# Gated two-layer block: VectorE instead of GpSimd sums the expert parts of the last six tiles

## The chip, the cores and the metric

One core of one Trainium2 chip. The time is device time in microseconds (us) of one launch of the whole kernel; lower is better. The kernel before took 240.04 us, the median of three runs (240.0 to 241.31).

## The reference

The input x has 32 x 64 rows of 128 values. Four residual blocks run one after the other on it; only the second is touched.

```python
x = x + tanh(g_xattn[0]) * attention0(ctx, ctx, layernorm(x))   # softplus weights, 16 heads
x = x + tanh(g_ffn[0])   * experts(layernorm(x))                # the block that is changed
x = x + tanh(g_xattn[1]) * attention1(layernorm(x), ctx, ctx)   # softmax, norm, W1/W2, norm
x = x + tanh(g_ffn[1])   * fp4_ffn(layernorm(x))                # 4-bit quantised gated FFN

def experts(x):                      # 8 experts of 128 x 128, top 2 of 8
    logits = x @ gate_w.T
    w, sel = top_k(logits, 2)
    w_full = scatter(softmax(w), sel)          # zero for six of the eight experts
    return einsum('ne,ned->nd', w_full, einsum('nc,edc->ned', x, expert_w))
```

All eight expert products are computed for each row, each is weighted (by zero for six of them), and the eight are summed and added to x.

## The kernel before

The 2048 rows are 16 tiles of 128 rows; x stays on the chip in `x_all`. There are two passes. Pass 1 does attention 0 and the experts, pass 2 attention 1 and the FFN. `step1(s)` and `step2(s)` are written for each engine: a step works at several tiles at once, each at another stage (`tile(s + 2)`, `tile(s - 1)`). A step is a generator whose `yield` numbers are places, and `woven` merges step s of pass 1 with step s - 17 of pass 2 in the order of these places. So the order on each engine is fixed by hand, and the engines meet by semaphores alone. From s = 9 to 16 steps of both passes run woven; from s = 17 on pass 2 is alone.

The eight experts of tile t: PE makes four products into M0 (L686) and four into M1 (L731). GpSimd makes the weights `wf` (L370 to L385) from the gate's top two. VectorE adds the weighted experts 0 to 3 to `x_all` one by one (`expert`, L937), expert 0 at the end of step t (L1083, behind a wait for `wf`), the others in step t + 1. ScalarE writes the weighted experts 4 to 7 to `part` (L531) in step t + 1. GpSimd then sums them in pairs to `psum3` (L390), sums the pairs (L392) and adds the sum to `x_all` (L402), also in step t + 1, which finishes x2 (signal `x2_ready`). `part` and `psum3` have two slots, by t % 2.

x2 of a tile is read late: its statistics on VectorE (L1153, through `row_stats`, recorded as L969) come eight steps later, `x2b` on GpSimd (L439) more.

Names of pass 2 that the steps below use, in the order of the work on a tile:
- *soft* (VectorE L1123): scores of attention 1 with the mask, into `sm`, and their row maximum. It is the first instruction of step2, so it stands right behind the end of the pass-1 step before.
- *pr* (ScalarE L645): the exponentials. Behind it in ScalarE's queue come *q2s* (L656), *prT* (L569), *zh* (L486, the last norm of a tile two steps on), and *xh* (L486 too).
- xh leads through PE (L785), ScalarE *xxT* (L591), PE (L800), ScalarE *hid* (L614) and PE (L830) to z; VectorE takes its statistics and ends the step with *mvR* (L1198 and twice L975).
- *lnR* (GpSimd L450, L452, L454): the scales and shifts of three norms in one go, made from mvR, read by zh and xh.
- *zg* and *x3* (GpSimd L465, L469): the result of attention 1 added to x; its statistics follow on VectorE.
- *vq* (GpSimd L363): quantised input of the FFN, transposed on PE (L826), which stands ahead of the L830 of another tile in PE's queue.
- *th* (ScalarE L651): the FFN's tanh; its first use needs a table load. *ha* (VectorE L1149) reads it.

soft of tile j runs at the start of step s = j + 13 and the three sums of tile t in step t + 1, so the sums of tile 11 to 15 belong to the steps whose successors begin with soft of tile 0 to 4.

Of the kernel before, what the change touches and what calls it, by code (L numbers as in the profile page):

```python
# [10 lines left out]
ALU = mybir.AluOpType  # L11
# [66 lines left out]
pv_ready den_ready rden_ready o_ready x1_ready  # L78
logits_ready moe0_ready moe1_ready max_ready idx_ready eq_ready e2_ready u2_ready u_ready d_ready rtop_ready wf_ready sumA part_ready pairs_ready four_ready x2_ready
wq_steps wq_abs wq_q1 wq_q wq_ready wqT_ready wqT_saved  # L80
# [7 lines left out]
def flamingo_block(nc, x, ctx, ctxT, keys, values, masks, gains_in, bias, gateT_in, expertT, W1, W2, cols, rows,  # L88
                   ffn_w, out):
    es = ExitStack()  # L90
    with es:
# [9 lines left out]
        sig = {n: sem(n) for n in SIGNALS}  # L101
# [121 lines left out]
        def tile(t):  # L223

            return [(t, t % 2)] if 0 <= t < TILES else []
# [10 lines left out]
        def freed(eng, s, t, slots):  # L236

            if from_(t, slots):
                eng.wait_ge(s, t - slots + 1)
# [3 lines left out]
        FIRST2, LAST2 = -8, TILES - 1 + 3  # L243
        AHEAD = 17
        WEIGHTS = -2
        CONSTS = 5 + E + 2
# [66 lines left out]
        def _(pool):  # L313
# [52 lines left out]
            def step1(s):  # L366
# [21 lines left out]
                for t, p in tile(s - 1):  # L388
                    pool.wait_ge(sig["part_ready"], t + 1)
                    pool.tensor_tensor(psum3[:, p, 0:2, :], part[:, p, 0:2, :], part[:, p, 2:4, :], ALU.add).then_inc(sig["pairs_ready"], 1)  # L390
                    pool.wait_ge(sig["pairs_ready"], t + 1)
                    pool.tensor_tensor(psum3[:, p, 2, :], psum3[:, p, 0, :], psum3[:, p, 1, :], ALU.add).then_inc(sig["four_ready"], 1)  # L392
                yield 0.88
# [5 lines left out]
                for t, p in tile(s - 1):  # L399
                    pool.wait_ge(sig["four_ready"], t + 1)  # L400
                    pool.wait_ge(sig["sumA"], 4 * t + 4)
                    pool.tensor_tensor(x_all[:, t, :], x_all[:, t, :], psum3[:, p, 2, :], ALU.add).then_inc(sig["x2_ready"], 1)  # L402
                yield 2.0
# [9 lines left out]
            def step2(s):  # L413
# [21 lines left out]
                for t, p in tile(s + 3):  # L435
                    if at(t, 0):
                        pool.wait_ge(sig["gains_ready"], 2)
                    freed(pool, sig["x3_ready"], t, 2)
                    pool.tensor_tensor(x2b[:, p, :], x_all[:, t, :], tbeta[:], ALU.add).then_inc(sig["x2b_ready"], 1)  # L439
                yield 0.67  # L440
# [34 lines left out]
        def _(act):  # L475
# [13 lines left out]
            def step1(s):  # L489
# [36 lines left out]
                for t, p in tile(s - 1):  # L526
                    act.wait_ge(sig["wf_ready"], t + 1)
                    act.wait_ge(sig["moe1_ready"], t + 1)
                    freed(act, sig["pairs_ready"], t, 2)
                    for e in range(DVE_E, E):  # L530
                        last = act.activation(part[:, p, e - DVE_E, :], M1[:, (e - 4) * D:(e - 3) * D], ACT.Copy, scale=wf[:, p, e:e + 1])  # L531
                    last.then_inc(sig["part_ready"], 1)
# [318 lines left out]
        def _(dve):  # L851
# [115 lines left out]
            def row_stats(row, slot, src, ready, t, done_s):  # L967
                dve.wait_ge(sig[ready], t + 1)
                dve.bn_stats(st[1][:, slot, row, :], src).then_inc(sig[done_s], 1)  # L969
# [8 lines left out]
            def step1(s):  # L978
# [106 lines left out]
                for t, p in tile(s + 2):  # L1085
                    dve.wait_ge(sig["x1_ready"], t + 1)
                    dve.bn_stats(st[0][:, p, 1, :], x_all[:, t, :]).then_inc(sig["statsX"], 1)
                yield 2.0
                if at(s, SETUP + 2):
# [26 lines left out]
            def step2(s):  # L1116
# [35 lines left out]
                for t, p in tile(s + 8):  # L1152
                    row_stats(1, p, x_all[:, t, :], "x2_ready", t, "statsA")  # L1153
                yield 0.30
# [92 lines left out]
```

## Time and profile before

| what | value |
|---|---|
| median of three runs | 240.04 us |
| profiled execution, its own time | 240.22 us |
| its span, first to last instruction | 238.4 us |
| granted TensorE clock, mean | 0.966 |
| busy: PE, VectorE (DVE) | 186.8 us, 198.9 us |
| busy: ScalarE (ACT), GpSimd (POOL) | 173.0 us, 171.8 us |

The times below are us from the start of the span. DVE is VectorE, ACT ScalarE, POOL GpSimd, PE the matrix engine TensorE. A number in brackets behind a row of a timeline is the time that the engine stood idle before it, with the instruction that ended the wait. L12 is line 12 of the kernel before. The granted clock is given as a share of 2.4 GHz.

### The profile page before, as it was taken

How to read it: one execution, taken by the hardware profiler on the slowest of the kernel's cores; microseconds unless marked ns; L12 is line 12 of the kernel's file. 1: busy time of each engine (PE TensorE's matmuls, PEld its weight loads, DVE VectorE, ACT ScalarE, POOL GpSimd, SP SyncE). 2: the span in 40 equal slices, each digit the busy share in tenths (PEclk: the TensorE clock that was granted, in tenths of full speed). 3: DMA queues.
4: the chain of work that ended last, by engine and by line, in shares of the span. 5: the costliest groups of instructions: out<-in, count | busy, mean ns of one | idle time of the engine just before them, and what ended most of it. 6: DMA issues, size and time to landing. Idle time of an engine off the chain costs nothing.

```text
span 238.4 us, 4890 instructions
## 1 busy us (share of the span) xinstructions
PE 186.8 (78%) x1019; PEld 136.3 (57%) x1019; DVE 198.9 (83%) x810; ACT 173.0 (73%) x504; POOL 171.8 (72%) x416
## 2 busy tenths in 40 slices
PE   0684968789999999978676667888888888768563
PEld 0573756567776777656343354666666666555352
DVE  5388999999998999997556579999999999898870
ACT  4693588479998788766587878888887887765541
POOL 3205134487789777999979889999988999899511
PEclk9999799999999999999799979999999999997997
DMA  6998998700000000000000000000000000000000
GB/s 176 342 353 273 329 303 276 245 1 3 0 0 5 0 0 1 4 0 0 1 0 4 1 0 0 12 15 11 11 14 15 11 10 6 12 12 11 22 14 22
DMA packets 11148, 15.00 MB, mean 63 GB/s; under 512 B 1520, under 2 KB 6128, under 8 KB 10992
## 3 DMA queue, kind: packets, MB, share of 16 engines
q1 hardware_dynamic: 10688, 14.65, 19.0%
q8 instruction: 9, 0.15, 0.3%
q14 instruction: 19, 0.16, 0.2%
q10 hardware_dynamic: 432, 0.05, 0.1%
HBM read 13.65 MB, written 1.05 MB: 62 GB/s over the span
## 4 chain that ended last, share of the span: by engine, by line
DVE 25%; POOL 24%; PE 23%; issue 17%; ACT 8%; POOLq 1%; DMA 1%; DVEq 0%; ACTq 0%
PE Y L674 5%; POOL lnR L452 5%; PE S L666 4%; DVE y L942 3%; PE M L731 2%; PE S L800 2%; DVE x_all L937 2%; PE M L686 2%; POOL lnR L450 2%; ACT xxT L591 2%; POOL top L375 2%; DVE w L1062 2%; PE S L830 2%; POOL psum L390 1%; PE S L785 1%
## 5 line engine op out<-in xcount | busy, mean ns | idle before, releaser
L674 PE MATMUL Y<-vblk,w 128*128 128x72 f32 x256 | 34.7, 280 | 3.3 <-DVE w L1062 3.0
L666 PE MATMUL S<-qexp,kexp 128*128 128x128 f32 (+1 forms) x128 | 31.3, 373 | 5.7 <-ACT qexp L503 3.8
L674 PEld LDWEIGHTS Y<-vblk,w 128*128 128x128 f32 x256 | 31.1, 193 | 5.8 <-DVE w L1062 5.7
L666 PEld LDWEIGHTS S<-qexp,kexp 128*128 128x128 f32 x128 | 25.7, 217 | 14.9 <-issue 8.6
L942 DVE SCALAR_TENSOR_TENSOR y<-S,kneg,rab 128x256 f32<-128x256 f32 x64 | 23.6, 410 | 4.7 <-PE S L666 4.2
L937 DVE SCALAR_TENSOR_TENSOR x_all<-M,wf,x_all 128x128 f32<-128x128 f32 x64 | 21.8, 340 | 4.1 <-POOL wf L385 3.6
L545 ACT ACTIVATE ex<-y 128x768 f32<-128x768 f32 x16 | 13.5, 843 | 10.8 <-DVE y L942 5.5
L452 POOL TENSOR_TENSOR lnR<-lnR,neghalf 128x3 f32<-128x3 f32 x20 | 17.3, 866 | 1.6
L686 PE MATMUL M<-weT,xT 128*128 128x512 f32 x32 | 16.7, 603 | 2.2 <-DVE x_all L937 2.1
L531 ACT ACTIVATE part<-M,wf 128x128 f32<-128x128 f32 x64 | 18.2, 367 | 0.3
L503 ACT ACTIVATE qexp<-S 32x128 f32<-32x128 f32 x64 | 17.0, 266 | 1.2 <-PE S L703 0.6
L363 POOL TENSOR_TENSOR hq<-hn,hs 128x352 f32<-128x352 f32 x16 | 12.5, 783 | 7.3 <-DVE hn L902 7.3
L731 PE MATMUL M<-weT,xT 128*128 128x512 f32 x32 | 17.3, 625 | 0.0
L969 DVE BATCH_NORM_STATS2 st<-S 128x6 f32<-128x128 f32 x32 | 8.7, 273 | 10.2 <-PE S L830 8.1
L840 PE MATMUL Y<-guT,xqT 128*128 128x352 f32 x32 | 14.8, 547 | 1.2 <-ACT xqT L628 1.1
L549 ACT ACTIVATE ex<-ex 128x768 f32<-128x768 f32 x16 | 13.5, 843 | 0.5
L343 POOL TENSOR_TENSOR ln<-mv,eps 128x1 f32<-128x1 f32 x16 | 3.1, 192 | 14.7 <-DVE mv L1003 14.6
L768 PE MATMUL M<-downT,hqT 128*128 128x128 f32 x96 | 13.5, 276 | 0.0
L523 ACT ACTIVATE q<-x_all,lnQ 128x128 f32<-128x128 f32 x16 | 7.7, 483 | 7.3 <-POOL lnQ L360 7.2
L591 ACT ACTIVATE xxT<-S,betab,cols_s 128x128 f32<-128x128 f32 x16 | 7.3, 458 | 7.6 <-PE S L785 7.6
L486 ACT ACTIVATE zh<-S,lnR 128x128 f32<-128x128 f32 x16 | 7.3, 458 | 7.6 <-POOL lnR L454 7.5
L761 PE MATMUL M<-guT,xqT 128*128 128x352 f32 x32 | 12.8, 483 | 0.0
(167 smaller groups left out, 634.4 us busy)
## 6 DMA issues: line engine op xcount, KB each, us to landing
vblk<-in_values SPq DMA_DIRECT2D x16, 288.0 KB, 4.1
kexp<-in_keys SPq DMA_DIRECT2D x16, 256.0 KB, 4.0
kT_all<-in_ctxT SPq DMA_DIRECT2D x1, 1024.0 KB, 8.7
out_x<-out_s SPq DMA_DIRECT2D x16, 64.0 KB, 1.5
x_all<-in_x SPq DMA_DIRECT2D x1, 768.0 KB, 8.2
w<-in_ffn_w SPq DMA_DIRECT2D x1, 576.0 KB, 7.1
weT<-in_expertT SPq DMA_DIRECT2D x1, 512.0 KB, 6.0
x_all<-in_x SPq DMA_DIRECT2D x1, 192.0 KB, 3.9
```

Of the source, the lines that this page charges most:

```text
L452: pool.tensor_tensor(norms[:, :, 2], norms[:, :, 1], neghalf[:, 0:3], ALU.pow).then_inc(sig["rstd2"], 1)
L503: last = act.activation(qexp[GW * g:GW * g + GW, p, g, :], S[GW * g:GW * g + GW, 2, 0:P], ACT.Copy, scale=float(HD) ** -0.5)
L531: last = act.activation(part[:, p, e - DVE_E, :], M1[:, (e - 4) * D:(e - 3) * D], ACT.Copy, scale=wf[:, p, e:e + 1])
L545: act.activation(ex[:, p], y[:, p], ACT.Exp).then_inc(sig["exp_done"], 1)
L549: act.activation(ex[:, p], ex[:, p], ACT.Ln, bias=1.0).then_inc(sig["ln_done"], 1)
L666: mm = pe.matmul(S[:, b, c0:c0 + G * n], kexp[:, t, 2 * b + half, :], qexp[:, p, :, SEQ * b + q0:SEQ * b + q0 + n], start=True, stop=True)
L674: mm = pe.matmul(Y[:, c], w[:, p, half, g, :], vblk[:, t, half, g, :], start=(half == 0), stop=(half == 1), skip_group_check=True)
L686: pe.matmul(M0[:, :], xT[:, p, :], weT[:, 0:4, :].rearrange("p e d -> p (e d)"), start=True, stop=True)\
L731: pe.matmul(M1[:, :], xT[:, p, :], weT[:, 4:8, :].rearrange("p e d -> p (e d)"), start=True, stop=True)\
L840: pe.matmul(Y[:, 0:FF], xqT[:, p, :], guT[:, 0, :], start=True, stop=True).then_inc(sig["gate_ready"], 1)
L937: dve.scalar_tensor_tensor(out=x_all[:, t, :], in0=M0[:, e * D:(e + 1) * D], scalar=wf[:, p, e:e + 1], in1=x_all[:, t, :], op0=ALU.mult, o ...
L942: return dve.scalar_tensor_tensor(out=y[:, p, 2 * c0:2 * c0 + 2 * G * n].rearrange("p (g b q) -> p g b q", g=G, b=2)[:, :, b, :], in0=S[:, ...
```

## The change

For tiles 10 to 15 (`LATE = 10`) the three adds leave GpSimd and stand in VectorE's step1, at its end, with new signals `pairs_late`, `four_late` and `x2_late`; tiles 0 to 9 stay as they were. The waits of the other engines are moved to the new signals accordingly.

```diff
--- before.py
+++ after.py
@@ -76,7 +76,7 @@
 q_ready xn_ready normT_ready queryT_ready qexp_saved xT_saved
 scores_ready y0_ready y1_ready exp_done ln_done w_ready
 pv_ready den_ready rden_ready o_ready x1_ready
-logits_ready moe0_ready moe1_ready max_ready idx_ready eq_ready e2_ready u2_ready u_ready d_ready rtop_ready wf_ready sumA part_ready pairs_ready four_ready x2_ready
+logits_ready moe0_ready moe1_ready max_ready idx_ready eq_ready e2_ready u2_ready u_ready d_ready rtop_ready wf_ready sumA part_ready pairs_ready four_ready pairs_late four_late x2_late x2_ready
 wq_steps wq_abs wq_q1 wq_q wq_ready wqT_ready wqT_saved
 q2_ready q2T_ready q2T_saved sc2_ready sm_ready pr_ready prT_ready prT_saved vatt_ready epsB_ready mvR_ready q2s_ready
 xh_ready xhT_ready xxT_saved hid_ready hid_saved z_ready zh_ready zg_ready x2b_ready x3_ready
@@ -242,6 +242,7 @@
         SETUP = -5
         FIRST2, LAST2 = -8, TILES - 1 + 3
         AHEAD = 17
+        LATE = 10
         WEIGHTS = -2
         CONSTS = 5 + E + 2
         QPARTS = ((0, 1), (1, 4), (4, TILES))
@@ -386,10 +387,11 @@
                         .then_inc(sig["wf_ready"], 1)
                 yield 0.88
                 for t, p in tile(s - 1):
-                    pool.wait_ge(sig["part_ready"], t + 1)
-                    pool.tensor_tensor(psum3[:, p, 0:2, :], part[:, p, 0:2, :], part[:, p, 2:4, :], ALU.add).then_inc(sig["pairs_ready"], 1)
-                    pool.wait_ge(sig["pairs_ready"], t + 1)
-                    pool.tensor_tensor(psum3[:, p, 2, :], psum3[:, p, 0, :], psum3[:, p, 1, :], ALU.add).then_inc(sig["four_ready"], 1)
+                    if t < LATE:
+                        pool.wait_ge(sig["part_ready"], t + 1)
+                        pool.tensor_tensor(psum3[:, p, 0:2, :], part[:, p, 0:2, :], part[:, p, 2:4, :], ALU.add).then_inc(sig["pairs_ready"], 1)
+                        pool.wait_ge(sig["pairs_ready"], t + 1)
+                        pool.tensor_tensor(psum3[:, p, 2, :], psum3[:, p, 0, :], psum3[:, p, 1, :], ALU.add).then_inc(sig["four_ready"], 1)
                 yield 0.88
                 for t, p in tile(s + 2):
                     freed(pool, sig["xn_ready"], t, 2)
@@ -397,9 +399,10 @@
                     row_norm(mv[0], ln[0], p, 1, t, "ve1", "rstd1", "nmr1")
                 yield 1.00
                 for t, p in tile(s - 1):
-                    pool.wait_ge(sig["four_ready"], t + 1)
-                    pool.wait_ge(sig["sumA"], 4 * t + 4)
-                    pool.tensor_tensor(x_all[:, t, :], x_all[:, t, :], psum3[:, p, 2, :], ALU.add).then_inc(sig["x2_ready"], 1)
+                    if t < LATE:
+                        pool.wait_ge(sig["four_ready"], t + 1)
+                        pool.wait_ge(sig["sumA"], 4 * t + 4)
+                        pool.tensor_tensor(x_all[:, t, :], x_all[:, t, :], psum3[:, p, 2, :], ALU.add).then_inc(sig["x2_ready"], 1)
                 yield 2.0
                 if SETUP <= s < SETUP + len(QPARTS):
                     query_part(s - SETUP)
@@ -436,6 +439,8 @@
                     if at(t, 0):
                         pool.wait_ge(sig["gains_ready"], 2)
                     freed(pool, sig["x3_ready"], t, 2)
+                    if t >= LATE:
+                        pool.wait_ge(sig["x2_late"], t - LATE + 1)
                     pool.tensor_tensor(x2b[:, p, :], x_all[:, t, :], tbeta[:], ALU.add).then_inc(sig["x2b_ready"], 1)
                 yield 0.67
                 if round_of(s) is not None:
@@ -526,7 +531,10 @@
                 for t, p in tile(s - 1):
                     act.wait_ge(sig["wf_ready"], t + 1)
                     act.wait_ge(sig["moe1_ready"], t + 1)
-                    freed(act, sig["pairs_ready"], t, 2)
+                    if t < LATE + 2:
+                        freed(act, sig["pairs_ready"], t, 2)
+                    else:
+                        act.wait_ge(sig["pairs_late"], t - LATE - 1)
                     for e in range(DVE_E, E):
                         last = act.activation(part[:, p, e - DVE_E, :], M1[:, (e - 4) * D:(e - 3) * D], ACT.Copy, scale=wf[:, p, e:e + 1])
                     last.then_inc(sig["part_ready"], 1)
@@ -1085,6 +1093,18 @@
                 for t, p in tile(s + 2):
                     dve.wait_ge(sig["x1_ready"], t + 1)
                     dve.bn_stats(st[0][:, p, 1, :], x_all[:, t, :]).then_inc(sig["statsX"], 1)
+                yield 1.00
+                for t, p in tile(s - 1):
+                    if t >= LATE:
+                        dve.wait_ge(sig["part_ready"], t + 1)
+                        if t < LATE + 2:
+                            dve.wait_ge(sig["x2_ready"], t - 1)
+                        dve.tensor_tensor(psum3[:, p, 0:2, :], part[:, p, 0:2, :], part[:, p, 2:4, :], ALU.add).then_inc(sig["pairs_late"], 1)
+                        dve.wait_ge(sig["pairs_late"], t - LATE + 1)
+                        dve.tensor_tensor(psum3[:, p, 2, :], psum3[:, p, 0, :], psum3[:, p, 1, :], ALU.add).then_inc(sig["four_late"], 1)
+                        dve.wait_ge(sig["four_late"], t - LATE + 1)
+                        dve.wait_ge(sig["sumA"], 4 * t + 4)
+                        dve.tensor_tensor(x_all[:, t, :], x_all[:, t, :], psum3[:, p, 2, :], ALU.add).then_inc(sig["x2_late"], 1)
                 yield 2.0
                 if at(s, SETUP + 2):
                     query_stats(2)
@@ -1150,7 +1170,11 @@
                         .then_inc(sig["a_ready"], 1)
                 yield 0.28
                 for t, p in tile(s + 8):
-                    row_stats(1, p, x_all[:, t, :], "x2_ready", t, "statsA")
+                    if t < LATE:
+                        dve.wait_ge(sig["x2_ready"], t + 1)
+                    else:
+                        dve.wait_ge(sig["x2_late"], t - LATE + 1)
+                    dve.bn_stats(st[1][:, p, 1, :], x_all[:, t, :]).then_inc(sig["statsA"], 1)
                 yield 0.30
                 for t, p in tile(s):
                     dve.wait_ge(sig["a_ready"], t + 1)
```

On VectorE, at the end of step 16 and the start of step 17 (mvR, then soft of tile 4), there stood before (psum is `psum3`, S and T are PSUM banks, `st` holds statistics):

```order
L969 BN_STATS st<-S 128x6 [waits z_ready]
L1198 TENSOR_SCALAR mvR<-soft 128x1 [waits nmr2,pr_ready]
L975 BN_AGGR mvR<-st 128x2 [waits nmr2,statsB]
L975 BN_AGGR mvR<-st 128x2 [waits nmr2,statsC]
L1123 ISA sm,soft<-T,same_batch 128x128 [waits pr_ready,sc2_ready]
```

and now the three adds of tile 15 stand between them:

```order
L977 BN_STATS st<-S 128x6 [waits z_ready]
L1222 TENSOR_SCALAR mvR<-soft 128x1 [waits nmr2,pr_ready]
L983 BN_AGGR mvR<-st 128x2 [waits nmr2,statsB]
L983 BN_AGGR mvR<-st 128x2 [waits nmr2,statsC]
L1102 TENSOR_TENSOR psum<-part 128x256 [waits part_ready]
L1104 TENSOR_TENSOR psum<-psum 128x128 [waits pairs_late]
L1107 TENSOR_TENSOR x_all<-x_all,psum 128x128 [waits sumA,four_late]
L1143 ISA sm,soft<-T,same_batch 128x128 [waits pr_ready,sc2_ready]
```

The same three rows stand in front of soft of tiles 0 to 3, behind expert 0 and the statistics of x1 (where there are any); for tile 10 nothing of soft stands behind them yet.

On GpSimd, in step 15 (lnR, then the sums of tile 14, zg and x3 of pass 2, then what leads to vq), there stood before:

```order
L450 TENSOR_TENSOR lnR<-mvR 128x3x2 [waits mvB,mvC,mvA,epsB_ready,xh_ready,q2_ready]
L452 TENSOR_TENSOR lnR<-lnR,neghalf 128x3 [waits ve2]
L454 TENSOR_TENSOR lnR<-lnR 128x3 [waits rstd2]
L390 TENSOR_TENSOR psum<-part 128x256 [waits part_ready]
L392 TENSOR_TENSOR psum<-psum 128x128 [waits pairs_ready]
L465 TENSOR_TENSOR zg<-zh,tgamma 128x128 [waits zh_ready]
L469 TENSOR_TENSOR x_all<-zg,x2b 128x128 [waits q2_ready,x2b_ready,zg_ready]
L402 TENSOR_TENSOR x_all<-x_all,psum 128x128 [waits sumA,four_ready]
L419 TENSOR_SCALAR vs<-vs,lnD 128x8 [waits v_steps,rstd3]
L363 TENSOR_TENSOR vq<-vn,vs 128x128 [waits v_q,v_sm]
```

and now:

```order
L455 TENSOR_TENSOR lnR<-mvR 128x3x2 [waits mvB,mvC,mvA,epsB_ready,xh_ready,q2_ready]
L457 TENSOR_TENSOR lnR<-lnR,neghalf 128x3 [waits ve2]
L459 TENSOR_TENSOR lnR<-lnR 128x3 [waits rstd2]
L470 TENSOR_TENSOR zg<-zh,tgamma 128x128 [waits zh_ready]
L474 TENSOR_TENSOR x_all<-zg,x2b 128x128 [waits q2_ready,x2b_ready,zg_ready]
L422 TENSOR_SCALAR vs<-vs,lnD 128x8 [waits v_steps,rstd3]
L364 TENSOR_TENSOR vq<-vn,vs 128x128 [waits v_q,v_sm]
```

The three adds are gone from between lnR and vq, and zg follows lnR. The order on PE, ScalarE and the DMA queue is the same as before; on ScalarE the wait in front of `part` reads `pairs_late` from tile 12 on.

## Rows read from the trace of the kernel before

**Rows 1.** Windows of all engines: length, busy us (instructions), then PEclk, DMA share, GB/s

```profile
110.00:120.00 10.00, 7.46 (x30) 4.61 (x30) 6.26 (x37) 6.14 (x21) 9.14 (x25) 0.83 0.00 1
120.00:130.00 10.00, 6.85 (x34) 4.35 (x35) 5.85 (x33) 8.14 (x29) 8.11 (x23) 1.00 0.01 2
130.00:140.00 10.00, 5.81 (x28) 3.24 (x26) 6.20 (x26) 8.07 (x24) 8.78 (x21) 1.00 0.00 1
140.00:160.00 20.00, 17.16 (x93) 12.22 (x92) 18.29 (x82) 16.22 (x54) 18.37 (x41) 0.91 0.02 6
```

**Rows 2.** Timeline of POOL: start, us, engine, line, operation, tiles, shapes

```profile
104.48 0.73 POOL L390 TENSOR_TENSOR psum<-part 128x256 f32<-128x256 f32 x1
...
105.71 0.19 POOL L343 TENSOR_TENSOR ln<-mv,eps 128x1 f32<-128x1 f32 x1
...
107.37 0.63 POOL L402 TENSOR_TENSOR x_all<-x_all,psum 128x128 f32<-128x128 f32 x1
107.96 0.23 POOL L370 TENSOR_TENSOR top<-top,negone 128x1 f32<-128x1 f32 x1
```

**Rows 3.** Timeline of DVE in steps 11 to 14

```profile
103.31 0.34 DVE L937 SCALAR_TENSOR_TENSOR x_all<-M,wf,x_all 128x128 f32<-128x128 f32 x1
...
107.61 0.54 DVE L1069 TENSOR_TENSOR x_all<-x_all,o_s 128x128 f32<-128x128 f32 x1
109.54 0.35 DVE L937 SCALAR_TENSOR_TENSOR x_all<-M,wf,x_all 128x128 f32<-128x128 f32 x1 [1.39 <-POOL wf L385]
...
113.62 0.26 DVE L1069 TENSOR_TENSOR x_all<-x_all,o_s 128x128 f32<-128x128 f32 x1
115.27 0.35 DVE L937 SCALAR_TENSOR_TENSOR x_all<-M,wf,x_all 128x128 f32<-128x128 f32 x1 [1.39 <-POOL wf L385]
...
115.74 0.27 DVE L1123 CUSTOM_DVE_ANT_0 sm<-T,same_batch 128x128 f32<-128x128 f32 x1
```

**Rows 4.** Timeline of DVE: two durations and a dependent run

```profile
90.47 0.42 DVE L1062 SCALAR_TENSOR_TENSOR w<-ex,y 128x256 f32<-128x256 f32 x1
...
130.10 1.11 DVE L937 SCALAR_TENSOR_TENSOR x_all<-M,wf,x_all 128x128 f32<-128x128 f32 x3
```

**Rows 5.** View by line of L1069: min/median/max ns of one, first and last start

```profile
L1069 DVE TENSOR_TENSOR x_all<-x_all,o_s x16: 258/282/537, 21.5 to 113.6; 128x128 f32<-128x128 f32 x16
```

**Rows 6.** Timeline of DVE in steps 14 to 17

```profile
122.14 0.32 DVE L937 SCALAR_TENSOR_TENSOR x_all<-M,wf,x_all 128x128 f32<-128x128 f32 x1
122.37 0.28 DVE L1123 CUSTOM_DVE_ANT_0 sm<-T,same_batch 128x128 f32<-128x128 f32 x1
...
128.01 0.24 DVE L975 BATCH_NORM_AGGREGATE mvR<-st 128x2 f32<-128x6 f32 x2
...
128.73 0.28 DVE L1123 CUSTOM_DVE_ANT_0 sm<-T,same_batch 128x128 f32<-128x128 f32 x1
...
135.24 0.24 DVE L975 BATCH_NORM_AGGREGATE mvR<-st 128x2 f32<-128x6 f32 x2
135.40 0.26 DVE L1123 CUSTOM_DVE_ANT_0 sm<-T,same_batch 128x128 f32<-128x128 f32 x1
...
138.00 0.52 DVE L1149 SCALAR_TENSOR_TENSOR ha<-th,Y 128x352 f32<-128x352 f32 x1 [1.34 <-ACT th L651]
```

**Rows 7.** Timeline of ACT in steps 15 to 17

```profile
123.94 0.46 ACT L486 ACTIVATE zh<-S,lnR 128x128 f32<-128x128 f32 x1
...
130.77 0.46 ACT L486 ACTIVATE zh<-S,lnR 128x128 f32<-128x128 f32 x1 [0.53 <-POOL lnR L454]
...
133.50 1.14 ACT L531 ACTIVATE part<-M,wf 128x128 f32<-128x128 f32 x4
...
136.21 1.28 ACT L651 ACT_TABLE_LOAD   x1
```

**Rows 8.** Timeline of POOL: lnR of step 15

```profile
129.32 0.20 POOL L450 TENSOR_TENSOR lnR<-mvR 128x6 f32<-128x6 f32 x1
```

**Rows 9.** Timeline of PE: transpose of vq

```profile
134.32 0.33 PE L826 MATMUL Y<-ident,vq 128*128 128x128 f32 x1 [0.90 <-POOL vq L363]
```

## The prediction

> **What bounds the kernel now.** The change touches the stretch from 103 to 140 us, in which the last steps of pass 1 are woven with the first of pass 2, so I read the busy time by stretch first. Between 110 and 140 us GpSimd is busy 9.14, 8.11 and 8.78 of each 10 us, and VectorE only 6.26, 5.85 and 6.20 [rows 1]. From 140 us on both are busy over 18.2 of 20 us [rows 1]. Taken alone this speaks for the change: VectorE has 11.7 us of idle time from 110 to 140, GpSimd has 4.0. But idle time counts only where it stands in the queue, so the timelines come next.
>
> GpSimd's: from the pair sum (L390, 104.48) to the next instruction behind the two sums (L343, 105.71) pass 1.23 us, and from the last add (L402, 107.37) to the next step's first instruction (L370, 107.96) 0.59 us [rows 2]. That is 1.82 us of its queue in this step, for one tile.
>
> VectorE's: it waits for GpSimd twice, 1.39 us each, both times at expert 0 (L937) for wf (L385), at 109.54 and 115.27 [rows 3]. After that its waits are of another kind: what it makes at the end of a step (soft, L1123: masked scores and their row maximum) starts pr on ScalarE, and pr stands in ScalarE's queue in front of q2s, prT, zh and xh, from which PE makes z, and z's statistics (mvR) end that step of VectorE. soft of tile 2 starts at 122.37 [rows 6], zh of tile 0 at 123.94 [rows 7], the mvR behind it at 128.01 [rows 6]. This loop soft, pr, zh, z, mvR, soft is what matters, for the three added instructions stand right in front of soft (the order listing shows it).
>
> **The change part by part.** *Removed from GpSimd:* three instructions in each of six steps. *Added to VectorE:* the same three for tiles 10 to 15. VectorE's 128x256 operation on SBUF took 0.42 us [rows 4], a 128x128 add 0.282 us in the median [rows 5], and a step from an instruction to one that needs its result costs some 0.03 us more than the duration, as three dependent ones took 1.11 us, 0.35 each [rows 4]. So 0.45 + 0.31, and 0.20 until an independent instruction behind the last: 0.95 us a tile, 5.7 us in all. The least that I can take is the three durations without gaps and with the last overlapped by 0.1, 0.85 us; below nothing is excluded, as nothing goes from that queue. The most is three adds each as late as the longest L1069 (0.537 against 0.282, 0.26 more [rows 5]): 1.75 us. I take 0.95, nearest to the median.
>
> *Added waits:* on VectorE for part_ready, with soft and all that hangs on it queued behind. ScalarE's parts wait for the pair sums of two tiles before, a whole step old: nothing. Likewise x2b and the statistics of x2 read sums that are eight or more steps old: nothing, also if a sum is 1 or 2 us late. PE and the DMA queues keep their order.
>
> *Steps up to soft of tile 1.* Without its waits for wf, VectorE goes from expert 0 (103.31) to the x1 add (107.61) in 4.30 us, 0.32 on to the next, then 4.08 (109.54 to 113.62), 0.32, and 0.47 from expert 0 to soft (115.27 to 115.74) [rows 3]. With 0.95 three times: 103.31 + 4.30 + 0.32 + 0.95 + 4.08 + 0.32 + 0.95 + 0.47 + 0.95 = 115.65, against 115.74. wf comes in time, as GpSimd's queue is up to 1.8 us shorter in each step. So three tiles are paid by the two waits of 1.39 us: -0.1 us. What follows (PE's work behind pr, z of tile 0) starts from soft, and so as before.
>
> *soft of tile 2:* 122.37 - 0.1 + 0.95 = 123.2. zh follows soft by 1.57 us (122.37 to 123.94), so 124.8; mvR follows zh by 4.07 (123.94 to 128.01), so 128.85, 0.85 late [rows 6, 7].
>
> *soft of tile 3:* 0.16 from mvR (135.24 to 135.40) and 0.23 for expert 0 (122.14 to 122.37), then 0.95: 130.2 against 128.73 [rows 6]. zh of tile 1 at 131.75 against 130.77, 1.0 late [rows 7]. Half a microsecond is caught up because before this zh waited 0.53 us for lnR, which GpSimd began only at 129.32, a microsecond behind mvR [rows 7, 8].
>
> *soft of tile 4:* before, mvR came 4.47 us behind zh (130.77 to 135.24), and in it PE stood idle 0.90 us for vq from GpSimd [rows 6, 7, 9]. Two GpSimd adds in front of vq are gone, so that wait goes: 131.75 + 3.57 = 135.3, 0.1 late. What is late next are ScalarE's parts of tile 15: they start 2.73 us behind zh and take 1.14 [rows 7], so they end at 135.6. Then 0.95: soft at 136.6 against 135.40, 1.2 us late.
>
> *From there on.* pr, then ScalarE's table load (1.28 us at 136.21 [rows 7]) and th; VectorE's ha waits 1.34 us for th [rows 6]. All move by 1.2 us, and behind them both engines are over nine tenths busy [rows 1], with no slack to win it back. What GpSimd is freed of in this step ends as its idle time. Sum: 0 + 1.2 = +1.2 us. The profiled execution took 240.22 us, so 241.4; it stands 0.18 above the median of 240.04, so 241.2 on that scale.
>
> **A rule weighed.** Where the x1 add met GpSimd's x_all add it took 0.54 us (107.61), and that GpSimd add ran from 107.37 to 108.00 [rows 2, 3]. The Trainium skill's "SBUF — State Buffer" (section "SBUF: two separate sides") states that a VectorE instruction with two SBUF inputs and a GpSimd instruction that reads SBUF exclude each other, the later blocked for the whole of the earlier; all 18 added instructions are of this kind. The trace agrees with it here. By the median row the last tile costs 0.95, by the rule at its worst 1.75, which is the upper bound above.
>
> **The rivals.** *The adds hide in idle time.* For it: VectorE's 11.7 idle us. Then what GpSimd held back comes off: 103.31 to 115.27 shrinks to 10.9 without the waits (-1.1 us), lnR at 129.32 could start 1.0 earlier, PE's wait of 0.90 goes: -3.0 us, 237.0. Against it: the idle time stands behind soft, where VectorE waits for the very z that soft starts, and the adds stand in front of it.
>
> *Slower: the adds wait themselves.* In the stretch of soft of tile 4 nothing covers a longer VectorE queue. If its three adds meet GpSimd instructions, 3 x 0.26 = +0.8. And PE idles longer behind each late pr. The granted clock was 0.83 from 110 to 120 us [rows 1], that is 3.4 of 10 us at 1.2 GHz; such a stretch makes up to 1.7 us of work late, I take half, 0.9, for one more of them. 241.2 + 0.8 + 0.9 = 242.9. It decides from the second effect on; one alone stays under 1%. Against it: next to soft GpSimd mostly runs the short lnR instructions, and the clock held 1.00 from 120 to 140 us although PE was busy only 6.85 and 5.81 of 10 us there [rows 1].
>
> *Nothing moves:* each late soft is caught up, the last too, if the parts of tile 15 come early: 240.0. It is the lower edge of the forecast.
>
> **How the numbers follow.** Forecast (240.0 to 242.3, at 241.2): 0.6. Hidden adds (237.0, up to 239 where only some hide): 0.2, of which 0.13 lie more than 1% under. Longer queue (242.9): 0.2. About 1%, 2.4 us, is what a measurement of this kernel tells from no change: under 237.6 is faster, over 242.4 slower. Faster 0.13; slower 0.2 and the forecast's upper edge 0.02, 0.22; within 0.65. The range from 237.6 to 243.2 leaves out 0.13 below and some 0.07 above.
>
> **What would show it.** Right: VectorE no longer waits at L937; three adds of 0.40 + 0.28 + 0.28 us before each soft; soft of tile 1 within 0.3 us of 115.74 and soft of tile 4 about 1.2 us after 135.40; GpSimd idle in front of lnR and zg; the same spacing behind 140 us. Wrong: soft of tile 4 before 135.4 (then zh did not hang on soft, and the first rival holds), or adds of over 0.5 us each, or a lower clock between 125 and 140 us.

## The result and the profile after

The changed kernel took 242.2 us in the median of 15 runs, the kernel before 240.61 in 15 runs beside it: a ratio of 1.0058 with a 95% interval of 1.0035 to 1.0081, that is +1.4 us (0.8 to 1.9). The ratio leaves out runs that took over 1.5% longer than the fastest of their kernel (here one, of 244.16 us), and is not the quotient of the two medians, which is 1.0066. The forecast was +1.2. The profiled execution took 242.68 us, its span is 240.7 us and its mean granted clock 0.949.

Where the work went is seen first in the busy time by stretch (columns as in [rows 1]):

```profile
110.00:120.00 10.00, 7.66 (x36) 4.99 (x35) 7.58 (x41) 6.05 (x21) 6.97 (x22) 0.86 0.00 1
120.00:130.00 10.00, 6.78 (x33) 4.31 (x32) 5.60 (x29) 7.02 (x25) 5.41 (x15) 0.97 0.01 2
130.00:140.00 10.00, 5.46 (x23) 2.95 (x23) 7.17 (x34) 7.71 (x24) 5.48 (x14) 1.00 0.00 0
140.00:160.00 20.00, 16.59 (x87) 12.05 (x88) 18.06 (x79) 15.66 (x52) 17.35 (x38) 0.91 0.02 5
```

From 110 to 140 us GpSimd's busy time fell from 26.0 to 17.9 us and VectorE's rose only from 18.3 to 20.4 [rows 1]: by idle time alone a good trade. The chain of waits (the work that ended last, followed back at each step to what released it) tells the other side. Its shares before:

```profile
DVE 25%; POOL 24%; PE 23%; issue 17%; ACT 8%; POOLq 1%; DMA 1%; DVEq 0%; ACTq 0%
```

and after:

```profile
DVE 32%; PE 23%; issue 19%; POOL 13%; ACT 10%; POOLq 1%; DMA 1%; DVEq 0%; ACTq 0%
```

GpSimd gave up 11 points of the chain, and VectorE and the issue share took 9 of them. VectorE's timeline, which answers to [rows 3] and [rows 6], shows in which places (L945 is expert 0, L1102 to L1107 the three sums, L1143 soft, L983 mvR, L1169 ha):

```profile
109.25 0.35 DVE L945 SCALAR_TENSOR_TENSOR x_all<-M,wf,x_all 128x128 f32<-128x128 f32 x1 [0.17 <-POOL wf L386]
...
109.72 0.41 DVE L1102 TENSOR_TENSOR psum<-part 128x256 f32<-128x256 f32 x1
...
114.51 0.34 DVE L945 SCALAR_TENSOR_TENSOR x_all<-M,wf,x_all 128x128 f32<-128x128 f32 x1
...
115.96 0.28 DVE L1143 CUSTOM_DVE_ANT_0 sm<-T,same_batch 128x128 f32<-128x128 f32 x1
...
123.16 0.29 DVE L1104 TENSOR_TENSOR psum<-psum 128x128 f32<-128x128 f32 x1
123.48 0.29 DVE L1107 TENSOR_TENSOR x_all<-x_all,psum 128x128 f32<-128x128 f32 x1
123.69 0.28 DVE L1143 CUSTOM_DVE_ANT_0 sm<-T,same_batch 128x128 f32<-128x128 f32 x1
...
130.55 0.28 DVE L1143 CUSTOM_DVE_ANT_0 sm<-T,same_batch 128x128 f32<-128x128 f32 x1
...
135.69 0.24 DVE L983 BATCH_NORM_AGGREGATE mvR<-st 128x2 f32<-128x6 f32 x2
135.85 0.42 DVE L1102 TENSOR_TENSOR psum<-part 128x256 f32<-128x256 f32 x1
136.31 0.29 DVE L1104 TENSOR_TENSOR psum<-psum 128x128 f32<-128x128 f32 x1
136.64 0.29 DVE L1107 TENSOR_TENSOR x_all<-x_all,psum 128x128 f32<-128x128 f32 x1
136.85 0.28 DVE L1143 CUSTOM_DVE_ANT_0 sm<-T,same_batch 128x128 f32<-128x128 f32 x1
...
139.48 0.52 DVE L1169 SCALAR_TENSOR_TENSOR ha<-th,Y 128x352 f32<-128x352 f32 x1 [1.37 <-ACT th L659]
```

The two waits for wf of 1.39 us each [rows 3] have become 0.17 us and nothing. In their place stand the sums, 1.00 us from the first of them to soft (135.85 to 136.85). This profile came to the stretch 0.23 us later than that of before (expert 0 of tile 11 at 103.54 against 103.31 [rows 3]). With that taken off, soft of tile 1 came at 115.73 against 115.74, and soft of tile 4 at 136.62 against 135.40 [rows 6]: nothing for the first tiles, +1.2 us at the last.

GpSimd's timeline shows what its freed time became, waits for VectorE and ScalarE:

```profile
122.81 0.37 POOL L455 TENSOR_TENSOR lnR<-mvR 128x6 f32<-128x6 f32 x1 [3.01 <-DVE mvR L983]
123.26 0.91 POOL L457 TENSOR_TENSOR lnR<-lnR,neghalf 128x3 f32<-128x3 f32 x1
...
125.63 0.45 POOL L470 TENSOR_TENSOR zg<-zh,tgamma 128x128 f32<-128x128 f32 x1 [1.19 <-ACT zh L491]
...
132.50 0.46 POOL L470 TENSOR_TENSOR zg<-zh,tgamma 128x128 f32<-128x128 f32 x1 [1.19 <-ACT zh L491]
...
140.33 0.46 POOL L470 TENSOR_TENSOR zg<-zh,tgamma 128x128 f32<-128x128 f32 x1 [2.70 <-ACT zh L491]
```

ScalarE's timeline, to be held against [rows 7]:

```profile
125.10 0.45 ACT L491 ACTIVATE zh<-S,lnR 128x128 f32<-128x128 f32 x1
...
131.97 0.45 ACT L491 ACTIVATE zh<-S,lnR 128x128 f32<-128x128 f32 x1
...
134.69 1.14 ACT L539 ACTIVATE part<-M,wf 128x128 f32<-128x128 f32 x4
...
137.69 1.28 ACT L659 ACT_TABLE_LOAD   x1
```

zh of tile 1 no longer waits for lnR, and PE's transpose of vq at 134.44 no longer for vq [rows 9].

### The profile page after: what moved, and what is told of

Its sections match the earlier page's. It is cut to its first block, busy times and chain, and to the rows that moved or that the text cites. A ratio compares the mean times of both kernels' runs of the same rounds, so it can differ in the third digit from the quotient of the medians.

```text
span 240.7 us, 4898 instructions
## 1 busy us (share of the span) xinstructions
PE 187.5 (78%) x1019; PEld 138.1 (57%) x1019; DVE 202.7 (84%) x828; ACT 172.3 (72%) x504; POOL 162.9 (68%) x398
## 4 chain that ended last, share of the span: by engine, by line
DVE 32%; PE 23%; issue 19%; POOL 13%; ACT 10%; POOLq 1%; DMA 1%; DVEq 0%; ACTq 0%
PE Y L682 5%; DVE x_all L945 4%; DVE y L950 4%; PE S L674 3%; POOL lnR L457 3%; PE S L808 2%; ACT xxT L599 2%; PE M L694 2%; PE M L739 2%; DVE w L1070 2%; PE S L793 2%; ACT xh L491 2%; PE S L838 2%; DVE mvR L983 2%; PE M L816 1%
## 5 line engine op out<-in xcount | busy, mean ns | idle before, releaser
L682 PE MATMUL Y<-vblk,w 128*128 128x72 f32 x256 | 36.1, 288 | 3.8 <-DVE w L1070 3.4
L682 PEld LDWEIGHTS Y<-vblk,w 128*128 128x128 f32 x256 | 32.6, 200 | 6.4 <-DVE w L1070 6.2
L674 PE MATMUL S<-qexp,kexp 128*128 128x128 f32 (+1 forms) x128 | 29.7, 361 | 6.8 <-ACT qexp L508 4.1
L674 PEld LDWEIGHTS S<-qexp,kexp 128*128 128x128 f32 x128 | 24.7, 210 | 15.4 <-issue 7.3
L945 DVE SCALAR_TENSOR_TENSOR x_all<-M,wf,x_all 128x128 f32<-128x128 f32 x64 | 21.7, 340 | 1.3 <-POOL wf L386 1.0
L457 POOL TENSOR_TENSOR lnR<-lnR,neghalf 128x3 f32<-128x3 f32 x20 | 17.7, 885 | 1.6
L977 DVE BATCH_NORM_STATS2 st<-S 128x6 f32<-128x128 f32 x32 | 8.8, 275 | 11.1 <-PE S L838 8.9
L739 PE MATMUL M<-weT,xT 128*128 128x512 f32 x32 | 17.2, 622 | 0.0
L776 PE MATMUL M<-downT,hqT 128*128 128x128 f32 x96 | 14.1, 285 | 0.0
L853 PE MATMUL T<-ident,pr 128*128 128x128 f32 x16 | 5.3, 329 | 10.3 <-ACT pr L653 10.3
L776 PEld LDWEIGHTS M<-downT,hqT 128*128 128x128 f32 x96 | 12.8, 203 | 0.0
```

Source lines behind the costliest of these rows:

```text
L457: pool.tensor_tensor(norms[:, :, 2], norms[:, :, 1], neghalf[:, 0:3], ALU.pow).then_inc(sig["rstd2"], 1)
L674: mm = pe.matmul(S[:, b, c0:c0 + G * n], kexp[:, t, 2 * b + half, :], qexp[:, p, :, SEQ * b + q0:SEQ * b + q0 + n], start=True, stop=True)
L682: mm = pe.matmul(Y[:, c], w[:, p, half, g, :], vblk[:, t, half, g, :], start=(half == 0), stop=(half == 1), skip_group_check=True)
L739: pe.matmul(M1[:, :], xT[:, p, :], weT[:, 4:8, :].rearrange("p e d -> p (e d)"), start=True, stop=True)\
L776: mm = pe.matmul(M1[:, 384:512], hqT[:, p, c, :], downT[:, c, :], start=False, stop=(c == 2))
L945: dve.scalar_tensor_tensor(out=x_all[:, t, :], in0=M0[:, e * D:(e + 1) * D], scalar=wf[:, p, e:e + 1], in1=x_all[:, t, :], op0=ALU.mult, o ...
```

## The experiments

Each kernel ran in rounds beside the kernel before on the same chip. For each I take from its profile three lengths: A, from expert 0 of tile 11 to soft of tile 4, the stretch that the change touches (behind the statistics, the sums of tile 15 come after soft of tile 4 and so outside A); B, from ha of tile 0 to ha of tile 15, where pass 2 runs alone; C, from there to the end of the span. One profile's B and C move by a microsecond or two (see below), so a verdict goes by the ratio, and A tells what happened in the place itself. The profiles of E2, E8 and E9 are of the shortest run of each (240.99, 240.09 and 237.64 us, against medians of 242.11, 241.63 and 238.16), so they can show less of a loss than the ratio.

| kernel | sums of tiles 10 to 15 | A | B | C | ratio (95%) |
|---|---|---|---|---|---|
| before | GpSimd | 32.09 | 90.18 | 10.2 | 1 |
| changed | VectorE, in front of soft | 33.31 | 89.51 | 11.7 | 1.0058 (1.0035 to 1.0081) |
| E1 | VectorE, behind statistics | 31.11 | 90.90 | 11.8 | 0.9984 (0.9952 to 1.0017) |
| E2 | 15 alone on VectorE, in front of soft | 32.25 | 89.89 | 11.0 | 1.0066 (1.0032 to 1.0100) |
| E3 | 10 to 14 on VectorE, in front of soft | 32.31 | 89.92 | 10.7 | 0.9981 (0.9953 to 1.0009) |
| E4 | left out | 26.88 | 89.90 | 11.3 | 0.9835 (0.9794 to 0.9875) |
| E5 | 12 to 15 on VectorE, behind statistics | 29.69 | 89.84 | 12.4 | 0.9929 (0.9890 to 0.9968) |
| E6 | 10, 11 in front of soft, 12 to 15 behind statistics | 29.30 | 91.73 | 11.7 | 0.9943 (0.9898 to 0.9987) |
| E7 | changed, tile 15 doubled | 34.16 | 90.88 | 12.3 | 1.0196 (1.0145 to 1.0247) |
| E8 | before, TensorE filled | 31.24 | 90.37 | 10.7 | 1.0012 (0.9980 to 1.0044) |
| E9 | E6, TensorE filled | 28.77 | 90.00 | 10.8 | 0.9898 (0.9851 to 0.9946) |
| E10 | E7, TensorE filled | 35.36 | 89.26 | 10.3 | 1.0061 (1.0026 to 1.0097) |

My theory: each sum in front of soft makes the loop soft, pr, zh, z, mvR, soft longer by its own length, and what GpSimd gives up pays for the first three tiles only.

### E4: the sums left out

What did freeing GpSimd bring by itself?

```diff
-                    if t >= LATE:
-                        dve.wait_ge(sig["part_ready"], t + 1)
...
-                        dve.tensor_tensor(x_all[:, t, :], x_all[:, t, :], psum3[:, p, 2, :], ALU.add).then_inc(sig["x2_late"], 1)
...
```

> The sums of tiles 10 to 15 are done by no engine: the weighted experts 4 to 7 of these tiles are left out of x. This prices what GpSimd's relief is worth without VectorE's adds. Theory: 2.5 to 3.0 us faster than before, ratio 0.987 to 0.990, as VectorE's two waits for wf, the late lnR of step 15 and PE's wait for vq go. Rival B (GpSimd's time in this stretch is worth nothing, as its queue waits for others anyway): within 0.5 us of before, ratio 0.998 to 1.002.

Measured 0.9835, -4.0 us, more than I expected. VectorE's timeline (L943 expert 0, L1129 soft, L975 the statistics):

```profile
108.91 0.35 DVE L943 SCALAR_TENSOR_TENSOR x_all<-M,wf,x_all 128x128 f32<-128x128 f32 x1 [0.17 <-POOL wf L386]
109.37 0.27 DVE L1129 CUSTOM_DVE_ANT_0 sm<-T,same_batch 128x128 f32<-128x128 f32 x1
113.77 0.27 DVE L1129 CUSTOM_DVE_ANT_0 sm<-T,same_batch 128x128 f32<-128x128 f32 x1
...
118.69 0.30 DVE L975 BATCH_NORM_STATS2 st<-S 128x6 f32<-128x128 f32 x1 [1.65 <-PE S L836]
...
124.72 0.30 DVE L975 BATCH_NORM_STATS2 st<-S 128x6 f32<-128x128 f32 x1 [1.50 <-PE S L836]
...
131.06 0.26 DVE L1129 CUSTOM_DVE_ANT_0 sm<-T,same_batch 128x128 f32<-128x128 f32 x1
```

From expert 0 of tile 11 (104.18) to soft of tile 1 pass 9.59 us, against 12.43 before and 12.42 in the changed kernel. So freeing GpSimd is worth 2.84 us there, nearly all of it the two waits of 1.39, and three tiles of sums eat the same 2.83. Over the whole of A it is worth 5.2 us, and the six sums take 6.4 of that back (26.88 to 33.31). About 1 us of either is the stretch at 1.2 GHz from 116 to 120 us, which both other profiles have and E4's doesn't: soft of tile 2 follows soft of tile 1 by 5.64 us in it (113.77 to 119.41), and by 6.63 before. The small result is the difference of two large terms. The rival of the expectation, that GpSimd's time in this stretch is worth nothing, is excluded.

### E2 and E3: the last tile by itself, and all but the last

```diff
-        LATE = 10
+        LATE = 15
```

> Only tile 15 is summed on VectorE, tiles 10 to 14 stay on GpSimd. Theory (the last tile's adds alone are not caught up): soft of tile 4 comes 0.95 us later than before, ratio 1.003 to 1.005, most of the change's loss. Rival A (each of the six tiles costs its share, 1.4 / 6): +0.2 us, ratio 1.001.

In E3 the sums of tile 15 go back to GpSimd, with the signals counted accordingly:

```diff
-                    if t < LATE:
+                    if t < LATE or t == TILES - 1:
...
-                    if t >= LATE:
+                    if LATE <= t < TILES - 1:
```

> Tiles 10 to 14 are summed on VectorE, tile 15 stays on GpSimd. Theory: soft of tile 3 is 1.5 us later than before, the mvR behind it 0.1 to 0.4 later, soft of tile 4 the same 0.1 to 0.4; ratio 1.000 to 1.002. Rival A (each tile costs its share): +1.2 us, ratio 1.005.

E2 came to 1.0066 and E3 to 0.9981. Both lie a little outside the expected ranges, E2 above and E3 below, but on opposite sides of 1 as the theory has it, and neither interval holds its rival's value. VectorE's timeline of E2:

```profile
134.16 0.24 DVE L983 BATCH_NORM_AGGREGATE mvR<-st 128x2 f32<-128x6 f32 x2
134.32 0.58 DVE L1102 TENSOR_TENSOR psum<-part 128x256 f32<-128x256 f32 x1
...
135.47 0.28 DVE L1143 CUSTOM_DVE_ANT_0 sm<-T,same_batch 128x128 f32<-128x128 f32 x1
```

mvR follows soft of tile 3 (127.64) by 6.52 us, as before (128.73 to 135.24, 6.51 [rows 6]); then come 1.15 us of sums where soft used to follow at once. That A is still only 0.16 us longer than before goes with the clock: E2's profile doesn't have the stretch at 1.2 GHz from 116 to 120 us (soft of tile 2 follows soft of tile 1 by 5.64 us), but one from 136 to 142 us, behind the late soft. How much of E2's loss is the sums and how much the clock is not shown. In E3, with five tiles on VectorE and the last on GpSimd, the last distance is this:

```profile
131.00 0.28 DVE L1148 CUSTOM_DVE_ANT_0 sm<-T,same_batch 128x128 f32<-128x128 f32 x1
136.29 0.26 DVE L1148 CUSTOM_DVE_ANT_0 sm<-T,same_batch 128x128 f32<-128x128 f32 x1
```

5.29 us, against 6.30 in the changed kernel: 1.01 us, the sums of one tile. So tiles 10 to 14 together are about free, and the loss of the changed kernel is that of its last tile.

### E1, E5 and E6: another place for the same adds

If the place decides and not the engine, the same adds cost less where VectorE waits for z. E1 moves all 18 to place 0.70 of the next step, between the two statistics of attention 1:

```diff
+                yield 0.70
+                for t, p in tile(s - 2):
+                    if t >= LATE:
+                        dve.wait_ge(sig["part_ready"], t + 1)
...
-                yield 1.00
-                for t, p in tile(s - 1):
-                    if t >= LATE:
...
```

> The same 18 adds on VectorE, but one step later and between the two statistics of attention 1, where VectorE waits for z, instead of in front of soft. Theory (the place in front of soft costs, the work does not): soft of tile 1 about 1.0 us earlier than in the kernel before, soft of tile 4 about 2.7 us earlier, the whole 2 to 3 us faster than before, ratio 0.988 to 0.993. Rival A (5.7 us more work on the busiest engine costs wherever it stands): about +1.4 us as in the changed kernel, ratio 1.004 to 1.008.

Measured 0.9984: a miss, for the rival too. Soft of tiles 1 to 4 followed each other faster than before (17.13 us against 19.66, 115.74 to 135.40 [rows 3, 6]), but 1.55 of these 2.53 us were lost ahead of them (13.98 us from expert 0 of tile 11 to soft of tile 1, against 12.43), and B and C of this profile are 2.3 us longer than before together. TensorE's timeline of E1 (L682 the values of attention 0, L739 an expert product):

```profile
108.62 1.22 PE L682 MATMUL Y<-vblk,w 128*128 128x72 f32 x8 [1.82 <-DVE w L1082]
110.02 1.96 PE L682 MATMUL Y<-vblk,w 128*128 128x72 f32 x8
111.99 1.91 PE L739 MATMUL M<-weT,xT 128*128 128x512 f32 x2
```

and the window behind it:

```profile
110.00:116.00 6.00, 6.00 (x19) 4.30 (x20) 3.21 (x15) 3.02 (x11) 2.38 (x8) 0.50 0.00 0
```

At place 0.70 of step 12 VectorE is not idle: the adds (106.52) stand in front of w (107.55), which feeds L682. TensorE idled 1.82 us and then ran from 110 to 116 us at a granted clock of 0.50, 1.2 GHz; the second half of L682 took 1.96 us where the changed kernel took 1.09. So E5 leaves tiles 10 and 11 on GpSimd and moves only the four whose new place is free:

```diff
-        LATE = 10
+        LATE = 12
...
+                yield 0.70
+                for t, p in tile(s - 2):
+                    if t >= LATE:
...
```

> Only tiles 12 to 15 go to VectorE, between the two statistics of attention 1 where it waits for z (as in e1_behind_soft); tiles 10 and 11 stay on GpSimd, so that VectorE's crowded steps 12 and 13 get nothing. Theory (the place in front of soft costs, the work does not): the late lnR of step 15 (1.0 us) and PE's wait for vq (0.9 us) go, soft of tile 4 about 1.9 us earlier, ratio 0.991 to 0.995. Rival A (VectorE's work costs wherever it stands): four of six shares, +0.9 us, ratio 1.004.

Measured 0.9929, within the expectation, and faster than both kernels. VectorE's timeline (L977 the statistics):

```profile
121.38 0.30 DVE L977 BATCH_NORM_STATS2 st<-S 128x6 f32<-128x128 f32 x1 [0.54 <-PE S L838]
...
125.83 0.41 DVE L1070 TENSOR_TENSOR psum<-part 128x256 f32<-128x256 f32 x1
...
127.42 0.30 DVE L977 BATCH_NORM_STATS2 st<-S 128x6 f32<-128x128 f32 x1 [0.49 <-PE S L838]
...
133.59 0.26 DVE L1143 CUSTOM_DVE_ANT_0 sm<-T,same_batch 128x128 f32<-128x128 f32 x1
```

The wait for z is still there with the adds inside it: 0.54 and 0.49 us are left, where E4, with no adds, waited 1.65 and 1.50 in front of the same statistics. There the adds cost nothing. In the step after that they use up the whole wait: soft of tile 4 follows soft of tile 3 by 5.46 us, against 5.29 in E4. E6 keeps tiles 10 and 11 of the change in front of soft and moves the other four:

```diff
+                for t, p in tile(s - 2):
+                    if t >= LATE + 2:
...
                 for t, p in tile(s - 1):
-                    if t >= LATE:
+                    if LATE <= t < LATE + 2:
```

> All six tiles on VectorE, 10 and 11 at the end of their step as in the change, 12 to 15 between the statistics. Theory: two waits of 1.39 us pay for two adds of 0.95 (soft of tile 1 about 0.9 us earlier than before), then lnR and vq as in e5_four_behind (1.9 us): 2.0 to 3.0 us faster, ratio 0.988 to 0.992. If it comes out as e5_four_behind or slower, the early gain is lost to something else, PE's clock first of all. Rival A: +1.4 us, ratio 1.006.

A is still shorter, 29.30, but the ratio is 0.9943, a miss by a little: B is 91.73 us, 0.8 to 2.5 longer than in any other kernel. The median of its twelve runs, 240.83 us against 240.68 for the kernel before, shows no gain, so E6 alone doesn't settle whether there is one. That led to the question of the clock.

### E7: the suspected cost doubled

Three more adds of the same kind, into a spare tile, stand between the sums of tile 15. Their result is not used.

```diff
+                        if t == TILES - 1:
+                            dve.tensor_tensor(spare[:, 0:2, :], part[:, p, 0:2, :], part[:, p, 2:4, :], ALU.add).then_inc(sig["spare_done"], 1)
...
```

> The changed kernel with three more adds of the same sizes (into a spare tile) for tile 15, in front of soft of tile 4. Theory: 0.9 to 1.0 us more than the changed kernel, soft of tile 4 that much later, ratio to before 1.008 to 1.012. Rival C (soft has slack and the loss comes from elsewhere, the clock or the shared port): no more than the changed kernel, ratio 1.004 to 1.007.

In the place itself it came near to what was expected: A grew from 33.31 to 34.16, 0.85 us. The ratio did not: 1.0196, some 3 us more than the changed kernel. The rival, no more than the changed kernel, is excluded. After the late soft, this profile ran at 1.2 GHz over the whole of the stretch from 142 to 148 us:

```profile
142.00:148.00 6.00, 6.00 (x20) 4.07 (x20) 4.83 (x23) 4.17 (x14) 4.40 (x11) 0.50 0.01 1
```

### E8, E9 and E10: TensorE kept busy

To test whether the clock makes these differences, products of the identity with itself (about 0.22 us each in a row, into banks that nobody reads at that time) were put where TensorE stood idle: 18 in the kernel before (E8) and in E6 (E9), 23 in E7 (E10). They compute nothing that is used.

```diff
+                    pe.matmul(Y[:, 0:128], ident[:], ident[:], start=True, stop=True)
...
                 yield 0.97
+                fill(s, {-3: 4, -2: 1, -1: 5}.get(s, 0), {0: 1, 1: 2}.get(s, 0))
                 for t, p in tile(s + 4):
                     pe.wait_ge(sig["pr_ready"], t + 1)
```

> The kernel before, with 18 added products of the identity with itself (128x128, into banks that nobody reads at that time) on TensorE, at the places where it stood idle: in front of the transposes of pr of tiles 1 to 5 and of the q2 transpose of step 18. They compute nothing that is used. Theory: the stretches at 1.2 GHz (116 to 120 and 140.4 to 143.7 us in the kernel before) follow these idle times and cost about 1 us each; with the first of them gone soft of tile 2 comes 5.6 instead of 6.6 us after soft of tile 1, and the kernel comes 1 to 2 us sooner, ratio 0.992 to 0.997. Rival: the clock has no part in it, the added products only lengthen TensorE's queue: 1.000 to 1.003, with the same low stretches or with none and the same spacing.

> The kernel of the run with two places (tiles 10 and 11 at the end of step1, 12 to 15 behind the statistics), with the same 18 added products on TensorE. Theory: that run lost its early lead (ha of tile 0 at 135.2) to the two stretches at 1.2 GHz at 128 to 133 and 142 to 148 us; without them it comes to 0.985 to 0.990, and the way from ha of tile 0 to ha of tile 15 is again below 90.5 us. Rival: the lead is lost to something else: 0.993 to 0.997 as without the products, and 91.5 us or more.

> The kernel of the doubled run (the changed kernel and three extra adds into a spare tile for tile 15), with 23 added products on TensorE, of which six stand in front of the transpose of pr of tile 4, where the extra adds made it late. Theory: of the 1.020 of the doubled run, 1.010 are the adds themselves and the rest is the longer stretch at 1.2 GHz behind them (141.6 to 148.2 us); with the products the ratio is 1.006 to 1.012 and that stretch is no longer than 3 us. Rival: the excess has nothing to do with the clock: 1.017 to 1.022.

E8 missed: 1.0012 is in the range of its rival, by which the clock has no part. Locally it did what was expected: the low stretch is gone, and soft of tile 2 follows soft of tile 1 by 5.64 us (115.84 to 121.48), not 6.63 (115.74 to 122.37 [rows 3, 6]). The windows of E8:

```profile
116.00:122.00 6.00, 5.20 (x29) 3.32 (x27) 3.44 (x23) 4.90 (x17) 5.27 (x16) 1.00 0.01 1
...
224.00:228.00 4.00, 2.98 (x6) 1.73 (x7) 2.52 (x7) 1.25 (x4) 1.19 (x2) 0.60 0.00 0
```

and of the kernel before:

```profile
116.00:122.00 6.00, 5.34 (x20) 3.40 (x20) 2.44 (x16) 4.36 (x15) 4.83 (x14) 0.72 0.01 1
...
224.00:228.00 4.00, 2.09 (x8) 1.32 (x9) 3.18 (x10) 1.75 (x6) 1.05 (x3) 1.00 0.06 16
```

The lead held through most of pass 2 (ha of tile 13 at 216.55 us against 217.99) and went at the end: E8's profile dropped to 1.2 GHz at 224 to 228 us, where the other stayed high, ha of tile 15 was 0.7 us ahead (227.49 against 228.18) and the end of the span 0.2. So in this pair of profiles a microsecond won in the middle is given back where the pipeline empties. E9 came to 0.9898 (238.16 us in the median, the fastest kernel that computes all), the edge of the expected range, with B back at 90.00; the window that had dropped in E6,

```profile
128.00:134.00 6.00, 5.45 (x21) 3.78 (x20) 4.72 (x22) 4.88 (x16) 4.23 (x10) 0.72 0.01 3
```

held in E9:

```profile
128.00:134.00 6.00, 4.85 (x25) 3.08 (x24) 5.11 (x23) 5.49 (x17) 4.83 (x12) 1.00 0.00 0
```

The intervals of E6 and E9 overlap, so by the ratio alone the gain of the products is not settled. The place of the sums is: E8 and E9 have the same 18 products and differ only in who does the sums and where, and came to 1.0012 and 0.9898, with intervals that lie apart. E10 came to 1.0061 against 1.0196 for E7; these two intervals lie apart. B fell by 1.6 us and the stretch of E7 is gone:

```profile
142.00:148.00 6.00, 4.64 (x25) 3.11 (x24) 5.43 (x26) 4.61 (x16) 5.32 (x12) 1.00 0.01 1
```

Two things don't fit a simple story. E10's profile had new low stretches at 110 to 116 (0.72) and 122 to 128 us (0.76), and its A is 1.2 us longer than E7's; and 2 of the 3 us by which its span is shorter come from C, where no product was added. So these runs show idle times that went without a low stretch behind them once they were filled, and that this gave about 1 us for one stretch (soft of tile 2 in E8). They don't settle which idle times bring a stretch about.

## Why the prediction was right, and where it was not

**The removed waits and the added work, up to soft of tile 1.** Forecast: two waits of 1.39 pay for three tiles of 0.95, so -0.1 us. Measured: 0.0, from waits of 2.78 us that shrank to 0.17, an x1 add that took 0.28 us instead of 0.54, and three times 0.97 to 0.99 of sums. E4 shows both terms apart, 2.84 and 2.83.

**soft of tiles 2 to 4.** Forecast 0.85, 1.5 and 1.2 us late; measured, with the 0.23 taken off, 1.09 (123.69 against 122.37), 1.59 (130.55 against 128.73) and 1.22. Another half microsecond came at tile 3, and 0.4 was caught up at tile 4, where the forecast had 0.3, as PE's wait for vq went. E2 shows this from the other side: with tile 14 still on GpSimd PE still waited 0.91 us for vq, and mvR came no sooner behind soft of tile 3 than before; and E3 gives the price of the last tile as 1.01.

**The last step's binding wait was not the one named, or not it alone.** The forecast let soft of tile 4 wait for ScalarE's parts of tile 15, which were to end at 135.6. They ended at 135.83 (135.60 with the 0.23 taken off), and the pair sum started at 135.85, but also 0.16 us behind the start of mvR, just as soft stood behind mvR before [rows 6]. mvR was itself later than forecast (135.69, or 135.46, against 135.3). So the parts are not shown to bind. Both arrived together, and that the number came out the same is in part luck.

**From soft of tile 4 to the end.** Forecast: the delay is kept. By the ratio it was, 1.4 us (0.8 to 1.9). In the one pair of profiles it grew by another 0.8 us: B was 0.7 us shorter, C 1.5 us longer. In C the granted clock differs: it was 1.00 until 235 us in the kernel before and 0.58 or less from 233 us on in the changed kernel, where TensorE's last three groups took 0.90, 0.80 and 1.49 us instead of 0.55, 0.49 and 0.93, 1.2 us more together. The table shows such differences between kernels that do the same in these stretches, so they are not put down to the change.

**The rule on the two sides of SBUF.** The added sums took 0.41 to 0.42, 0.29 and 0.29 us, the rows of before for such operations [rows 4, 5], so the upper bound of 1.75 us a tile was not met. The Trainium skill's "SBUF — State Buffer" (section "SBUF: two separate sides") states that the engine that comes later is blocked for the whole of the earlier one's instruction. The changed kernel doesn't show that: GpSimd's L457 ran from 123.26 to 124.17, and VectorE's sum that began at 123.48 took 0.29 us, as the one that had begun before it, at 123.16. E2 shows a part of it: its pair sum at 134.32 took 0.58 us beside a 128x128 operation of GpSimd that ended at 134.62:

```profile
134.16 0.46 POOL L444 TENSOR_TENSOR x2b<-x_all,tbeta 128x128 f32<-128x128 f32 x1
```

That is 0.16 us longer than the 0.42 of the changed kernel; blocked until x2b ended, it would have been 0.30 longer. The row in which the prediction saw agreement is of this kind too: blocked until GpSimd's add ended at 108.00, the x1 add at 107.61 would have been 0.39 us longer, and it was 0.26 longer than the median [rows 2, 3, 5]. GpSimd's spans in a profile are rough, so these rows don't settle the rule.

**The first rival** (the adds hide) fell for the reason given, and E5 supports that: the adds of four tiles hide, all but 0.17 us, where VectorE waits. But I had mis-added its price. With both waits of 1.39 gone the way from 103.31 to 115.27 shrinks by 2.8 us, not by 1.1, for I had left the added sums in a case in which they cost nothing. It should have stood near 235.3, and E4 measured -4.0 us. **The second rival** (adds that wait themselves, and a lower clock) did not come about: in the changed kernel the clock stayed at 0.97 and 1.00 from 120 to 140 us. E7 shows that it was near: 0.85 us more in that place became some 3 us in the whole. **Nothing moves** is excluded by the interval.

## What to carry to other kernels

Idle time of an engine takes up added work only if the work stands where the engine waits: here the same three adds cost 1 us a tile in front of soft, which starts the loop that VectorE itself waits for, and hid inside that wait half a step later. Price what is freed and what is added apart, best by a run that leaves the work out: here, in the stretch A, a gain of 5.2 us and a cost of 6.4 looked like a change that does almost nothing. When a late instruction leaves TensorE idle, look at the granted clock in the stretch behind it before trusting a sum of durations.

## What the runs showed of the hardware that was not expected

The granted clock falls to 1.2 GHz for some 3 to 7 us at a time, and where it does changes with edits that hardly touch TensorE. The stretch at 116 to 120 us in the kernel before, behind an idle time of 1.19 us of TensorE, is missing in E2, E4, E5 and E6, and in E8 and E9 with their products; each time soft of tile 2 followed soft of tile 1 by 5.6 to 5.9 us, not 6.63. The same kernel's runs differ as well: of E8's twelve, the five with a mean granted clock of 0.954 or more took 240.09 to 240.54 us, the seven with 0.951 or less 241.62 to 242.47. An idle time alone doesn't decide it: the changed kernel idled 0.94 us at 108.93 and kept its clock, while E10 had the same idle time at 108.55 and dropped; E5 idled 1.40 us at 129.00 and kept it, while E6 idled 1.41 us at 127.23 and dropped at 129. What does decide it was not found.
